# Attention and gated FFN on one core: the weighted sum of a unit moved between two score pairs

### Which function is being tuned?

```python
x = L0_attn_x                                   # (16, 512, 256), float32
x = x + layernorm(attention(layernorm(x)))
x = x + layernorm(ffn(layernorm(x)))
# attention: 16 heads of 16, T = 512
q = rope(x @ wq);  lat = x @ w_down;  k = rope(lat @ wk_up);  v = lat @ wv_up
scores = q k^T * scale, masked: a key's page of 64 must not be later than the query's
out = softmax(scores) v @ wo
# ffn, hidden size 1024
h = silu(x w1 * s1) * (x w2 * s2); h = gelu(h h1 * sh1); h = gelu(h h2 * sh2); h w3 * s3
```

### What does the change do?

For each unit the weighted sum is issued between the two score pairs of the second next unit instead of ahead of both. The waits inside `scores` and `weigh` stay as they are, as do the other engines' programs.

```diff
                 for gk in range(STEPS - 1):
+                    if 2 * gk + 4 < PAIRS:
+                        scores(b, 2 * gk + 4)
                     weigh(b, gk)
-                    for u in (2 * gk + 4, 2 * gk + 5):
-                        if u < PAIRS:
-                            scores(b, u)
+                    if 2 * gk + 5 < PAIRS:
+                        scores(b, 2 * gk + 5)
                     if gk % TT == 1 and gk > TT:
                         turn_group(b, gk // TT - 1)
```

### What did one profiled run look like?

One profiled execution on the slowest core, in us unless ns is written; L12 is line 12 of the kernel. 1 busy time (PEld: TensorE's weight loads), 2 busy tenths in 40 slices (PEclk: granted clock), 3 DMA queues, 4 the chain that ended last, 5 costly groups with the idle time before them and its releaser, 6 DMA issues.

```text
span 2351.7 us, 36488 instructions
## 1 busy us (share of the span) xinstructions
PE 2245.4 (95%) x13600; PEld 1044.8 (44%) x13600; DVE 1466.3 (62%) x2901; ACT 1009.0 (43%) x1499; POOL 76.8 (3%) x80
## 2 busy tenths in 40 slices
PE   5959999999999999999999999999999999999988
PEld 2333544444454444444444444444444444444444
DVE  5563766657576675766667576666757666574543
ACT  3434435263543535344253534425353443535432
POOL 1000000000000000000000000000000000000000
PEclk8766999999999999999999999999999999999999
DMA  3220000000000000000000000000000000000000
GB/s 130 74 87 19 19 20 24 5 28 19 28 19 10 29 9 28 19 28 19 10 26 12 28 19 28 19 9 25 14 28 19 28 19 1 31 16 19 1 10 11
DMA packets 43342, 58.20 MB, mean 25 GB/s; under 512 B 4144, under 2 KB 32176, under 8 KB 43184
## 3 DMA queue, kind: packets, MB, share of 16 engines
q1 hardware_dynamic: 42544, 54.75, 6.9%
q10 hardware_dynamic: 640, 1.05, 0.1%
HBM read 30.10 MB, written 8.39 MB: 16 GB/s over the span
## 4 chain that ended last, share of the span: by engine, by line
PE 83%; issue 7%; DVE 6%; ACT 1%; ACTq 1%; DMA 1%; POOL 0%; DVEq 0%; POOLq 0%
PE ps L912 44%; PE ps L860 11%; PE ps L1002 8%; PE ps L871 8%; DVE mx L688 4%; PE ps L975 3%; PE ps L831 2%; PE ps L791 2%; PE ps L881 2%; PE ps L808 1%; PE ps L824 1%; PE ps L816 1%; ACTq L375 1%; ACT xnT L349 1%; DMA q<-rot 0%
## 5 line engine op out<-in xcount | busy, mean ns | idle before, releaser
L688 DVE TENSOR_REDUCE mx<-ps 128x2 f32<-128x256 f32 (+3 forms) x512 | 401.2, 821 | 161.1 <-PE ps L1002 152.4
L449 ACT ACTIVATE tmp<-ps,s_sb 128x512 f32<-128x512 f32 x256 | 175.9, 687 | 713.5 <-PE ps L912 709.1
L912 PE MATMUL ps<-hid_b,h_sb 128*128 128x512 f16 x2048 | 481.3, 380 | 0.0
L912 PE MATMUL ps<-hid_a,h_sb 128*128 128x512 f16 x2048 | 447.6, 379 | 1.7 <-DVE tmp L607 1.6
L396 ACT ACTIVATE hid_b<-ps 128x1024 f32<-128x1024 f32 (+3 forms) x512 | 327.9, 706 | 178.5 <-PE ps L860 173.3
L912 PEld LDWEIGHTS ps<-hid_b,h_sb 128*128 128x128 f16 x2048 | 181.8, 98 | 287.3 <-issue 64.0
L912 PEld LDWEIGHTS ps<-hid_a,h_sb 128*128 128x128 f16 x2048 | 199.8, 98 | 245.8 <-issue 10.8
L1002 PE MATMUL ps<-k,q 20*128 20x128 f32 (+3 forms) x2048 | 262.5, 516 | 27.9 <-DVE mx L688 17.1
L860 PE MATMUL ps<-q,k 21*128 21x512 f32 (+3 forms) x2048 | 280.9, 503 | 3.7 <-ACT hid_b L396 2.0
L912 PE MATMUL ps<-turned,w_sb 128*128 128x512 f16 x1024 | 236.2, 383 | 7.5 <-DVE tmp L607 7.5
L871 PE MATMUL ps<-hid_b,v_sb 128*17 128x512 f32 (+3 forms) x2048 | 198.9, 462 | 10.3 <-issue 7.3
(11 more groups left out here) (95 smaller groups left out, 1795.5 us busy)
## 6 DMA issues: line engine op xcount, KB each, us to landing
xt<-in_x SPq DMA_DIRECT2D x16, 512.0 KB, 3.8
k<-rot SPq DMA_DIRECT2D x256, 32.0 KB
hid_a<-in_h SPq DMA_DIRECT2D x16, 512.0 KB, 4.4
x1n<-in_x SPq DMA_DIRECT2D x16, 512.0 KB, 3.8
out<-tmp SPq DMA_DIRECT2D x16, 512.0 KB, 2.9
q<-rot SPq DMA_DIRECT2D x224, 32.0 KB
hid_a<-in_w SPq DMA_DIRECT2D x6, 512.0 KB, 5.1
q<-rot ACTq DMA_DIRECT2D x32, 32.0 KB
```

The lines of the kernel that those rows point to most:

```text
L449: nc.scalar.activation(tmp[:, m % 2, :], ps[:, m % banks, :], ACT.Gelu, scale=s_sb[:, n, m:m + 1]).then_inc(done, 1)
L688: nc.vector.tensor_reduce(negmax[g // 2][:, 2 * pair:2 * pair + 2, g % 2, t], ps[:, max_bank(u, pair, f):max_bank(u, pair, f) + 2, 0:n], A ...
L912: last = nc.tensor.matmul(out_, lhs, rhs, start=(k == 0 and n == 0), stop=(k == src.shape[1] - 1 and n == len(pairs) - 1), skip_group_chec ...
```

### What were the times without the change?

| | before |
|---|---|
| median of three runs | 2347.16 us (2338.54 to 2352.58) |
| profiled execution, its own time | 2353.6 us |
| its span in the profile | 2351.7 us |
| TensorE (PE) busy | 2245.4 us, 95% |
| VectorE (DVE) busy | 1466.3 us, 62% |
| ScalarE (ACT) busy | 1009.0 us, 43% |
| scores L860, share of the chain that ended last | 11% |
| weighted sums L871, share of that chain | 8% |

### Did it help?

The edit cost 1.8% of the run time.

| | before | changed |
|---|---|---|
| median time, four runs each | 2344.95 us (2338.54 to 2352.58) | 2392.71 us (2378.32 to 2421.79) |
| ratio, 95% interval | | 1.0182 (1.0118 to 1.0246) |
| profiled execution's span | 2351.7 us | 2386.1 us |
| TensorE busy | 2245.4 us | 2282.9 us |
| score pairs L860: matmul busy | 280.9 us | 325.0 us |

The ratio leaves out one disturbed run of the changed kernel (2421.79 us). The change made the kernel slower by 1.2% to 2.5%.

A forecast was written before the change was run, and what follows sets the result against it. TensorE was taken to set the attention's pace. Scores were to go from 13.89 to 15.93 us a batch, 2.04 more, 33 us in 16 batches less some slack: 2374 us, range 2345 to 2412 us.

The forecast's parts named there:

- The direction and the pace-setter: In the attention, TensorE sets the pace; no instruction is added or removed, lost overlap adds time; slower had chance 0.72.
- The transposes as a break: Transposes (0.59 us) between pairs 15 and 16, and 23 and 24, make 0.48 and 1.07 us be paid singly.
- Pair 12 waiting for the exponential of pair 9: That exponential starts only as pair 11 is about to, so pairs 11 and 12 cost 0.88 + 0.65 us.
- the strongest way to no change: Pair 12 finds its exponential ready three times a batch: 1.95 of 2.04 us go, about 2349 us; within half a per cent 0.19.
- The front of each batch: At the start of the attention, pair 4 was to hide behind pair 3 at no cost.
- The sum: Score costs of one batch's attention, priced by neighbours: 13.89 us before, 15.93 after, 2.04 more, 33 us in 16 batches.
- The groups: Groups of four units in a batch's attention: 0.36 us more for the first, 0.84 for each of the other two.
- a slack that was not worked out: Some slack left by the exponentials, taken off the 33 us for 16 batches; no size was given.

### Why was the prediction right, and where it missed?

**The main cause.** The change made the kernel slower because it parted score pairs that overlapped on TensorE. A pair uses two of the four row groups; a pair of 512 columns takes 1.06 us alone, and two of them back to back take 1.07 us together. With the weighted sum between the two pairs of a unit, and the next unit's first pair as the new neighbour, a group of four units spends 4.65 us on scores instead of 3.96, and the attention of a batch takes 31.83 us instead of 30.08, which is 28 us in 16 batches. With a tiny full-row matmul ahead of every pair, so that none has a neighbour, a group takes 17.50 us at half clock in the old order and 17.50 us in the new one; without those matmuls it takes 11.98 and 13.52 us at that clock. The whole attention of the first batch, with those matmuls, takes 65.50 us in the old order and 65.26 us in the new one at the same mean clock. So, at one clock, the difference between the orders is the neighbours. Of the 1.75 us a batch, 0.81 went away when the transposes were moved out from between two pairs, and 0.67 is the first pair of 256 columns, which now runs alone at the front of the batch. The Trainium skill says, in TensorEngine Tiling (Array Packing), Key Properties, that different tiles can load weights and multiply in parallel; the trace agrees, by the 1.06 and 1.07 us.

**The direction and the pace-setter: right.** The prediction said that TensorE sets the pace in the attention, that nothing is removed, and that the time goes up by what neighbours no longer share. TensorE is busy all through the groups of the changed kernel (7.89 of 7.89 us), and the stretch outside the attention is unchanged at 107.79 us a batch.

**The transposes as a break: right, and near in size.** It said that the transposes between pairs 15 and 16, and 23 and 24, make a short pair of 0.48 us pay for itself. With the transposes moved ahead of pair 15 a batch took 31.02 us instead of 31.83, or 0.41 us for each of the two breaks.

**Pair 12 waiting for the exponential of pair 9: right.** It said that pairs 11 and 12 would not overlap, 0.88 + 0.65 us. They took 1.48 us, and so did pairs 19 and 20, one group later. The timeline of the changed kernel shows why: the weight load of pair 20 (the last line) follows an idle time that ends with ScalarE's exponential.

```profile
1069.64 0.30 PEld L860 LDWEIGHTS ps<-q,k 21*128 21x128 f32 x4 [0.21 <-ACT hid_b L396]
1069.64 1.55 PE L860 MATMUL ps<-q,k 21*128 21x384 f32 x8
...
1070.49 0.30 PEld L860 LDWEIGHTS ps<-q,k 21*128 21x128 f32 x4 [0.55 <-ACT hid_b L396]
```

So the strongest way to no change, this exponential being ready in time, did not come about.

**The front of each batch: missed.** The sum let pair 4 hide behind pair 3 at the start of the attention, at no cost. Pair 4 needs the exponential of pair 1, as does the first weighted sum, and by then pair 3 is done. So pair 4 runs alone, and the weighted sum starts behind it; the chain of the changed kernel:

```profile
1053.43 1.08 PE ps L860 x6
1054.52 0.02 issue
1054.54 1.03 ACT hid_b L396
1055.57 0.14 issue
1055.71 0.70 PE ps L860 x4
1056.41 0.98 PE ps L871 x8
```

The stretch from pair 1 to the first weighted sum grew from 2.30 to 2.97 us, 0.67 us a batch or 11 us in all.

**The groups: over-sized by about as much.** The sum charged 0.36 us for the first group and 0.84 for each of the other two; they grew by 0.06, 0.54 and 0.55. In a later group the scores took 4.65 us and not the 4.80 of the sum: lone pairs of 128 columns cost 0.42 us and not 0.48, the two pairs held by the exponential 1.48 and not 1.53. The first weighted sum of a group took 0.98 us instead of 1.05, and a gap of 0.08 us ahead of it went away, which the sum had not counted. By luck the two misses nearly cancel: 2.04 us a batch was forecast, 1.75 measured.

**The clock: not in the sum.** The forecast of 2374 us was 27 us above the time before, which is the sum's 33 us less a slack that was not worked out; that it came close to those 28 us is partly luck. The ratio of 1.0182 (1.0118 to 1.0246) is 43 us above 2344.95. Over whole runs the mean clock was 0.953 to 0.964 with the change (0.944 in its longest run, of 2421.79 us), and 0.962 to 0.967 in eight runs of the kernel before; at 0.964 on both sides the spans are 2376.4 and 2343.4 us, 33 us apart. In the profiles the attention of the first batch, with its clock at 0.65 instead of 0.82, grew by 7.73 us, and that of the second, at 0.63 in both kernels, by 3.52 us, twice what a batch at full clock loses. So the neighbours account for about 28 us at full clock and a few more where the clock is low, and most of the rest goes with a lower clock. That the change itself lowers the clock in the first batches is suggested by these numbers, and not shown: no run isolated it.

### What carries over to other kernels?

On an engine that runs in program order, look at what stands next to what: two equal score pairs on different row groups cost here about as much as one when they were neighbours (1.07 us against 1.06), and a full-row matmul of only 8 columns between them made both pay. When a reordering changes no work, list the neighbours before and after, price each block from the trace as alone or together, and break the list wherever a wait or another instruction falls between, the first unit of the loop included. A new releaser in a list of waits, such as ScalarE waiting for the weighted sum here, is not yet a cause; take the suspected overlap away from both orders and see whether the difference stays.

### What was not expected of the hardware?

With a tiny matmul ahead of every pair from pair 4 on, which parts all neighbours, the granted clock fell while TensorE was busy. In one attention of the old order with the tiny matmuls ahead of each pair, the clock went from 1.00 to 0.50 (the lower of its two levels, 1.2 of 2.4 GHz) with no idle time in the windows before or at the fall:

```profile
1410.00:1416.00 6.00, 6.00 (x54) 2.52 (x53) 3.18 (x14) 4.54 (x6) 1.01 (x1) 1.00 0.23 77
1416.00:1422.00 6.00, 6.00 (x58) 2.93 (x50) 2.36 (x7) 3.92 (x6) 0.00 (x0) 0.96 0.27 87
1422.00:1428.00 6.00, 6.00 (x28) 2.23 (x26) 0.00 (x0) 2.22 (x3) 0.00 (x0) 0.50 0.00 0
```

Before the fall it ran lone pairs on two of four row groups, tiny matmuls, and weighted sums of 17 output rows per column group. The attention took 52.10 us there and up to 68.34 us elsewhere, against 30.08 in the kernel before, and the whole kernel lost 469 us (2813.27 against 2344.59). At full clock the first group lost 2.33 us (6.83 to 9.16); four such stretches in 16 batches would be an estimated 149 us, so most of the loss went with the clock. With the same tiny matmul ahead of even pairs only, which parts no neighbours, the clock stayed at 1.00 in the attention of all 14 later batches, with 29.52 to 30.16 us each. So here the loss of overlap came with a second price, the clock that TensorE is granted. Whether the lone pairs lowered it or the tiny matmuls themselves, twice as many as in the kernel that kept its clock, is not shown.
